# Holding two tile loads per stage until a column block of the next dense stage is done

## The chip, the cores and the metric

The program runs on the eight cores of one Trainium2 chip. Each core has five engines with instruction streams of their own: TensorE (PE; its weight loads are PEld), VectorE (DVE), ScalarE (ACT), GpSimd (POOL) and SyncE (SP). They meet through semaphores. SP and POOL issue the transfers, which all run on the core's 16 DMA engines; SP's and POOL's requests stand in separate queues. The metric is the device time of one execution in microseconds (us), that of the slowest core.

## The reference

One layer block over x of shape [2, 4096, 4096], in four steps, each added to x after a layernorm:

```
x = x + attention(layernorm(x)) @ Wo           # 32 query heads, one key/value head, ALiBi, causal
x = x + ffn(layernorm(x))
x = x + layernorm(x) @ weight.T + bias
x = x + ffn(layernorm(x))

def ffn(x):                                    # x as 4 streams of 1024 columns
    x_norm = x * rsqrt(mean(x * x) + eps)
    H_res  = sinkhorn(x_norm @ W_res.T + base) # 4x4 per token, 50 rounds
    H_pre, H_post = softmax(...), softmax(...) # 4 each per token
    H_res  = (1 - g) * I + g * H_res
    y      = sum_n(H_pre[n] * x[n]) @ W_branch # 1024 x 1024
    return H_res @ x + H_post * y              # the mixing of the streams
```

## The kernel before

Each core owns 1024 tokens: eight tiles of 128 tokens by 4096 columns. The first half of the span (to about 1140 us) projects keys, values and queries and does the attention. The change is in the second half.

**Dense stages.** Stages 0 and 1 multiply the attention output with Wo, for tiles 0 to 3 and 4 to 7; stages 2 and 3 do the third step of the layer for the same two halves. A stage has eight column blocks of 512 columns. A block is 16 groups of eight 128x128x512 matmuls (line 931): four slices of the weights (`wsl`, 1 MB each, four buffers, `w4` = 0 to 3) by four tiles (`t`), each tile in its own PSUM bank `psm`. The usual order takes all four tiles with slice 0, then with slice 1 and so on, so slice buffers come free one per four groups. Block 0 of stages 2 and 3 goes the other way, all four slices for tile 0, then for tile 1: there each slice is held until the last tile's turn. After the fourth slice of a tile `s_mm` goes up by one, so a finished block counts 4. In stages 2 and 3 a one-row matmul (line 936) adds the bias row `brow`.

VectorE evicts each result into `xs` by adding the old x (line 1485), ScalarE copies and squares it for the statistics (lines 1204, 1209), and TensorE transposes and multiplies it for the logits of the ffn (lines 955, 972).

**SP's queue** (`sync_program`). For each block in turn: four loads of `xs` (and in stages 2 and 3 of `brow` ahead of them), the four weight slices of the next block as their buffers come free, then the four stores of this block's results to DRAM. All this stands in one order on one queue.

**The ffn** of a finished stage q runs beside the matmuls of stage q + 1 as "quarter" q (quarters 0 to 2; the last runs after stage 3 in another way). VectorE starts with the row sums (line 1513), the logits, and the fifty Sinkhorn rounds on small tiles (lines 1612 to 1628). Then come the quarter's four tiles `t16` = 4q to 4q + 3. Each is loaded from DRAM whole (2 MB) into one of three buffers `xbuf`, VectorE sums the streams (lines 1664, 1671), ScalarE makes the first terms (line 1231) and `xp_bf` (line 1241), TensorE transposes it (line 981) and multiplies with W_branch (line 1049), VectorE mixes (lines 1689, 1701), and in quarters 0 and 1 the tile is normalised for stages 2 and 3.

**What sets the order.** The order on TensorE, VectorE and ScalarE is fixed when the program is written out: `merge` takes steps of four lists by their due times (`PLAN`, `mm_due` and their like), so an eviction of a dense block has its place between two given Sinkhorn rounds. The loads and stores of `xbuf` are issued by POOL, in the order of the loop at the end of `gpsimd_program` (load_in, store_out): the loads of a quarter's first two tiles follow each other, and the third load comes after the first store. A load waits for its rows to be stored by SP (`d_xst`), for the buffer's last store (`d_xo`), and in quarters 0 and 1 for the normalisation that reads the buffer (`s_na`).

Of the kernel before, what the change touches and what calls it, by code (L numbers as in the profile page):

```python
# [244 lines left out]
def build_program(debug=False):  # L245
# [161 lines left out]
    def sem(name):  # L407
        return top.enter_context(nc.semaphore(name))
# [52 lines left out]
    s_mm = sem("s_mm")  # L461
# [50 lines left out]
    def in_slot(t16):  # L512
        return (2 * t16) % 3

    def out_slot(t16):
        return (2 * t16 + 1) % 3
# [4 lines left out]
    def stores_of_slot(t16):  # L521
        return sum(1 for u in range(t16 + 1) if out_slot(u) == out_slot(t16))
# [101 lines left out]
    def gpsimd_program(g):  # L624
# [89 lines left out]
        def load_in(t16):  # L714
            q, u = t16 // 4, t16 % 4
            src = x1_d if q < 2 else x3_d
            tile = 4 * (q % 2) + u

            g.wait_ge(d_xst[u], 16 * 4 * (q + 1))
            g.wait_ge(d_xst[u + 4], 16 * 4 * (q + 1))  # L720
            if t16 >= 2:
                g.wait_ge(d_xo[out_slot(t16 - 2)], 16 * stores_of_slot(t16 - 2))
            if 2 <= t16 < 10:
                g.wait_ge(s_na, 2 * (t16 - 1))
            g.dma_start(xbuf[:, in_slot(t16), :], src[128 * tile:128 * (tile + 1), :]
                        ).then_inc(d_xb[in_slot(t16)], 16)

        def store_out(t16):
# [5 lines left out]
                        ).then_inc(d_xo[out_slot(t16)], 16)  # L734

        load_in(0)
        load_in(1)
        for q in range(3):
            store_out(4 * q)
            load_in(4 * q + 2)  # L740
            store_out(4 * q + 1)
            load_in(4 * q + 3)
            store_out(4 * q + 2)
            store_out(4 * q + 3)
            if q < 2:
                load_in(4 * q + 4)
                load_in(4 * q + 5)
# [1147 lines left out]
```

## Time and profile before

| | us |
|---|---|
| runs | 2314.37 median of 3 (2312.54 to 2445.22) |
| profiled execution | 2312.75 |
| its span (first to last instruction, core 5, the slowest) | 2311.2 |
| spans of cores 0 to 7 | 2296.6, 2305.8, 2302.5, 2290.7, 2301.4, 2311.2, 2297.1, 2303.9 |
| TensorE busy | 2152.0 (93% of the span) |
| VectorE busy | 1553.8 (67%) |
| ScalarE busy | 1130.3 (49%) |
| POOL busy | 194.4 (8%) |
| moved by DMA | 462.79 MB, 200 GB/s on average |
| `xbuf` loads: 12 of 2048 KB | 12.7 from issue to landing (median) |
| `wsl` loads: 64 and 64 of 1024 KB | 7.8 and 8.3 (median) |

The mean granted TensorE clock is 0.981 to 0.986 of full speed on all cores. A timeline row reads: start and duration in us, engine, line, operation, what is written and read, how many instructions were merged into the row, and in brackets how long the engine stood idle just before and which engine or transfer released it. In the second half on core 5, stage 1 runs from about 1365 us, stage 2 from about 1629 us and stage 3 from about 1903 us to about 2177 us.

### The profile page before, as it was taken

How to read it: one execution, taken by the hardware profiler on the slowest of the kernel's cores; microseconds unless marked ns; L12 is line 12 of the kernel's file. 1: busy time of each engine (PE TensorE's matmuls, PEld its weight loads, DVE VectorE, ACT ScalarE, POOL GpSimd, SP SyncE). 2: the span in 40 equal slices, each digit the busy share in tenths (PEclk: the TensorE clock that was granted, in tenths of full speed). 3: DMA queues.
4: the chain of work that ended last, by engine and by line, in shares of the span. 5: the costliest groups of instructions: out<-in, count | busy, mean ns of one | idle time of the engine just before them, and what ended most of it. 6: DMA issues, size and time to landing. Idle time of an engine off the chain costs nothing.

```text
span 2311.2 us, 49424 instructions; the slowest of 8 cores (2290.7 to 2311.2 us)
## 1 busy us (share of the span) xinstructions
PE 2152.0 (93%) x18272; PEld 1306.1 (57%) x18272; DVE 1553.8 (67%) x3025; ACT 1130.3 (49%) x1568; POOL 194.4 (8%) x335
## 2 busy tenths in 40 slices
PE   3899999999999999999899999999999999999785
PEld 3788655667776777766554444444444444444332
DVE  5899545567777777777310038987588857886287
ACT  4788533455666666666432232465325652342340
POOL 1132211111111111100000000000000000000100
PEclk9999999999999999999999999999999999999887
DMA  9999688889999999999767777698867868688566
GB/s 253 317 318 321 121 122 113 120 124 120 120 117 120 121 125 123 122 107 111 202 201 218 219 233 261 191 301 274 264 211 235 286 212 285 201 258 282 169 253 257
DMA packets 177834, 462.79 MB, mean 200 GB/s; under 512 B 11616, under 2 KB 11904, under 8 KB 165504
## 3 DMA queue, kind: packets, MB, share of 16 engines
q0 software_dynamic: 58336, 163.86, 43.6%
q1 hardware_dynamic: 119264, 295.77, 40.1%
q8 instruction: 151, 2.47, 0.4%
q14 instruction: 83, 0.68, 0.1%
HBM read 489.22 MB, written 144.71 MB: 274 GB/s over the span
## 4 chain that ended last, share of the span: by engine, by line
PE 75%; DVE 10%; DMA 7%; issue 4%; ACT 3%; SPq 0%; DVEq 0%; ACTq 0%; POOLq 0%
PE psm L931 31%; PE psq L829 18%; PE pss L854 7%; PE pv L870 7%; DMA xt<-xq 3%; DVE probs L1472 2%; PE pskv L815 2%; PE psy L1049 2%; PE pskv L812 2%; PE psT L794 2%; PE psD L1033 1%; PE psF L955 1%; DMA wsl<-wo_bf_d 1%; ACT q_bf L1166 1%; DVE Tb L1623 1%
## 5 line engine op out<-in xcount | busy, mean ns | idle before, releaser
L931 PE MATMUL psm<-wsl,actT 128*128 128x512 bf16 x4096 | 925.0, 380 | 6.6 <-DMA wsl<-wbt_bf_d 3.8
L1472 DVE TENSOR_TENSOR probs<-pss,mask 128x1024 f32<-128x1024 f32 (+6 forms) x585 | 534.0, 938 | 189.7 <-PE pss L854 167.4
L931 PEld LDWEIGHTS psm<-wsl,actT 128*128 128x128 bf16 x4096 | 389.6, 98 | 454.6 <-issue 23.4
L1188 ACT ACTIVATE probsT<-probs 128x1024 bf16<-128x1024 f32 (+1 forms) x436 | 454.4, 1046 | 367.0 <-DVE probs L1472 359.4
L829 PE MATMUL psq<-lnT_own,wq_bf 128*128 128x512 bf16 x2048 | 507.3, 380 | 7.2 <-DMA wq_bf<-wq 4.6
L870 PEld LDWEIGHTS pv<-vt,probsT 128*128 128x128 bf16 x3446 | 228.1, 98 | 106.5 <-issue 21.9
L1485 DVE TENSOR_TENSOR xs<-psm,xs 128x512 f32<-128x512 f32 x128 | 87.4, 686 | 295.7 <-PE psm L931 194.0
L870 PE MATMUL pv<-vt,probsT 128*128 128x129 bf16 x3446 | 268.9, 220 | 15.9 <-ACT probsT L1188 7.1
L854 PE MATMUL pss<-q_bf,kfm 128*128 128x128 bf16 x3446 | 264.5, 219 | 16.6 <-ACT q_bf L1166 7.8
L1204 ACT ACTIVATE xb<-xs,nm 128x512 bf16<-128x512 f32 x128 | 92.1, 720 | 375.5 <-DVE xs L1485 374.5
L829 PEld LDWEIGHTS psq<-lnT_own,wq_bf 128*128 128x128 bf16 x2048 | 184.6, 98 | 160.4 <-issue 10.9
L854 PEld LDWEIGHTS pss<-q_bf,kfm 128*128 128x128 bf16 x3446 | 210.4, 98 | 23.5 <-issue 22.2
L1689 DVE SCALAR_TENSOR_TENSOR xbuf<-xbuf,cf 128x1024 f32<-128x1024 f32 x144 | 175.1, 1277 | 0.0
L1422 DVE BATCH_NORM_STATS2 bn<-xt 128x6 f32<-128x512 f32 x256 | 155.8, 678 | 26.4 <-DMA xt<-xq 24.8
L638 POOL DMA_DIRECT2D wq_bf<-wq x128 | 68.2, 540 | 469.4 <-PE psq L829 460.1
L1139 ACT ACTIVATE ln_bf<-xt,mbcol,rcol 128x2048 bf16<-128x2048 f32 x64 | 103.2, 1662 | 0.5 <-POOL mbcol L643 0.5
L1218 ACT COPY xbT<-psF 128x1024 bf16<-128x1024 bf16 x64 | 64.0, 1000 | 68.3 <-PE psF L955 61.3
L1209 ACT ACTIVATE sqj<-xs,nm 128x512 bf16<-128x512 f32 x128 | 90.5, 707 | 0.0
L794 PE MATMUL psT<-ident,ln_bf 128*128 128x128 bf16 x1024 | 64.3, 222 | 21.0 <-ACT ln_bf L1139 20.6
L1231 ACT ACTIVATE xbuf<-xbuf,bi,cf 128x1024 f32<-128x1024 f32 x48 | 56.6, 1233 | 35.0 <-DMA xbuf<-x_d 20.8
L794 PEld LDWEIGHTS psT<-ident,ln_bf 128*128 128x128 bf16 x1024 | 60.1, 99 | 21.2 <-issue 21.1
L1049 PE MATMUL psy<-wbr_s,xpT 128*128 128x512 bf16 x256 | 60.0, 389 | 5.7 <-ACT xpT L1248 5.7
(169 smaller groups left out, 1710.2 us busy)
## 6 DMA issues: line engine op xcount, KB each, us to landing
wsl<-wo_bf_d SPq DMA_DIRECT2D x64, 1024.0 KB, 7.8
wsl<-wbt_bf_d SPq DMA_DIRECT2D x64, 1024.0 KB, 8.3
xt<-xk SPq DMA_DIRECT2D x48, 1024.0 KB, 9.9
wq_bf<-wq POOLq DMA_DIRECT2D x128, 256.0 KB, 10.1
wo_bf_d<-wo POOLq DMA_DIRECT2D x32, 1024.0 KB, 11.7
wbt_bf_d<-wbt POOLq DMA_DIRECT2D x32, 1024.0 KB, 20.7
x_d<-xs SPq DMA_DIRECT2D x128, 256.0 KB, 9.0
xbuf<-x_d POOLq DMA_DIRECT2D x12, 2048.0 KB, 12.7
```

Source lines behind the costliest of these rows:

```text
L794: ins = pe.transpose(psT[fg][:, ff, :], ln_bf[:, n % 2, 128 * f:128 * (f + 1)], ident[:])
L829: ins = pe.matmul(banks[half][:], wq_bf[slot_of(quarter)][:, f % 8, :], lnT_own[:, f, 512 * half:512 * (half + 1)], start=(f == 0), stop=( ...
L854: ins = pe.matmul(pss[n % 2][:, 128 * k:128 * (k + 1)], kfm[:, 128 * kc:128 * (kc + 1)], q_bf[:, h % 2, 128 * i:128 * (i + 1)], start=True ...
L870: ins = pe.matmul(pv[pg % 2][:, i % 2, :], probsT[:, n % 3, 128 * k:128 * (k + 1)], vt[:, kc, :], start=(b == 0), stop=(b == min(NW[h], 4 ...
L931: ins = pe.matmul(psm[t][:], actT[st % 2][:, f, 128 * t:128 * (t + 1)], wsl[k % 4][:, ff, :], start=(f == 0), stop=(f == NF - 1 and st < 2))
L1049: ins = pe.matmul(psy[:, 512 * half:512 * (half + 1)], xpT[:, c, :], wbr_s[:, c, 512 * half:512 * (half + 1)], start=(c == 0), stop=(c == 7))
L1139: act.activation(ln_bf[:, n % 2, c0:c1], xt[:, n % 3, c0:c1], AF.Identity, bias=mbcol[:, n % 2:n % 2 + 1], scale=rcol[:, n % 2:n % 2 + 1]) ...
L1188: act.activation(probsT[:, n % 3, 0:w], probs[:, n % 2, 0:w], AF.Exp, scale=SLOPES[h]).then_inc(s_ex, 1)
L1204: act.activation(xb[:, p, t % 2, :], xs[:, e % 8, :], AF.Identity, bias=nm[:, tile:tile + 1], scale=1.0, accum_out=sum1[:, st % 2, t, cb:c ...
L1422: ins = v.bn_stats(bn6[:, n % 2, g8, :], xt[:, n % 3, 512 * g8:512 * (g8 + 1)])
L1472: ins = v.tensor_tensor(probs[:, n % 2, 128 * pos:128 * (pos + cnt)], pss[n % 2][:, 128 * pos:128 * (pos + cnt)], mask[:, 128 * b:128 * (b ...
L1689: v.scalar_tensor_tensor(dst, xbuf[:, in_slot(t16), 1024 * j:1024 * (j + 1)], cf[:, u, 4 * i + j:4 * i + j + 1], dst, ALU.mult, ALU.add).t ...
```

## The change

The first two loads of each quarter (`u` 0 and 1) get one more wait. Load `u` of quarter q waits until stage q + 1 has finished its first (`u` = 0) or second (`u` = 1) column block. This touches six loads: tiles 0, 1, 4, 5, 8 and 9. Each engine issues the same instructions in the same order as before; only the waits ahead of these six differ.

```diff
@@ gpsimd_program, load_in(t16) @@
             if 2 <= t16 < 10:
                 g.wait_ge(s_na, 2 * (t16 - 1))
+            if u < 2:
+                g.wait_ge(s_mm, 4 * (8 * (q + 1) + 1 + u))
             g.dma_start(xbuf[:, in_slot(t16), :], src[128 * tile:128 * (tile + 1), :]
                         ).then_inc(d_xb[in_slot(t16)], 16)
```

## Rows read from the trace of the kernel before

**Rows 1.** Page, part 4: the chain that ended last, by engine

```profile
PE 75%; DVE 10%; DMA 7%; issue 4%; ACT 3%; SPq 0%; DVEq 0%; ACTq 0%; POOLq 0%
```

**Rows 2.** Timeline of POOL on core 5, stages 1 and 2

```profile
1373.25 1.13 POOL L725 DMA_DIRECT2D xbuf<-x_d  x2 [285.59 <-DMA x_d<-xs]
...
1636.96 1.22 POOL L725 DMA_DIRECT2D xbuf<-x_d  x2 [32.79 <-DMA x_d<-xs]
```

**Rows 3.** Busy by window: PE, PEld, DVE, ACT, POOL, clock, DMA share, GB/s

```profile
1370.00:1400.00 30.00, 27.16 (x133) 12.47 (x132) 23.20 (x98) 8.32 (x28) 1.10 (x2) 0.95 0.99 313
```

**Rows 4.** Source view of line 549: slices issued at 1372.7 and at 1406.4 us

```profile
L549 SPq DMA_DIRECT2D wsl<-wo_bf_d x1: 377/377/377, 1372.7 to 1372.7; - x1
...
DMA to landing us min/median/max: 23.2/23.2/23.2
...
DMA to landing us min/median/max: 8.0/8.0/8.0
```

**Rows 5.** Timeline of TensorE on core 5, stage 1

```profile
1396.23 2.75 PE L931 MATMUL psm<-wsl,actT 128*128 128x512 bf16 x8 [2.84 <-DMA wsl<-wo_bf_d]
...
1476.29 0.61 PE L981 MATMUL psF<-ident,xp_bf 128*128 128x128 bf16 x8 [0.84 <-ACT xp_bf L1241]
```

**Rows 6.** Timeline of TensorE on core 3, stage 1

```profile
1385.84 1.89 PE L931 MATMUL psm<-wsl,actT 128*128 128x512 bf16 x8 [1.93 <-DMA wsl<-wo_bf_d]
...
1464.22 0.61 PE L981 MATMUL psF<-ident,xp_bf 128*128 128x128 bf16 x8 [0.83 <-ACT xp_bf L1241]
```

**Rows 7.** Timeline of VectorE on core 5: start of quarters 0 and 1, block 1's eviction

```profile
1367.03 0.19 DVE L1513 TENSOR_REDUCE nd<-sum 128x4 f32<-128x32 f32 x1 [2.36 <-ACT sqj L1209]
...
1422.22 0.69 DVE L1485 TENSOR_TENSOR xs<-psm,xs 128x512 f32<-128x512 f32 x1 [2.19 <-PE psm L931]
...
1631.05 0.19 DVE L1513 TENSOR_REDUCE nd<-sum 128x4 f32<-128x32 f32 x1 [2.36 <-ACT sqj L1209]
```

**Rows 8.** Timeline of VectorE on core 3: start of quarters 0 and 1

```profile
1357.56 0.19 DVE L1513 TENSOR_REDUCE nd<-sum 128x4 f32<-128x32 f32 x1 [2.37 <-ACT sqj L1209]
...
1618.99 0.19 DVE L1513 TENSOR_REDUCE nd<-sum 128x4 f32<-128x32 f32 x1 [2.37 <-ACT sqj L1209]
```

**Rows 9.** Timeline of TensorE on core 5, stage 2, blocks 0 and 1

```profile
1635.31 1.89 PE L931 MATMUL psm<-wsl,actT 128*128 128x512 bf16 x8 [0.37 <-DMA wsl<-wbt_bf_d]
1638.56 0.37 PE L936 MATMUL psm<-brow,onesb 1*128 1x512 bf16 x1 [1.36 <-DMA brow<-bias_bf_d]
...
1662.10 1.89 PE L931 MATMUL psm<-wsl,actT 128*128 128x512 bf16 x8 [1.18 <-DMA wsl<-wbt_bf_d]
...
1668.62 3.62 PE L931 MATMUL psm<-wsl,actT 128*128 128x512 bf16 x16
```

**Rows 10.** Waits of TensorE on core 5, 1130 to 2311 us: total, times, longest

```profile
PE psm L931 <- DMA wsl<-wbt_bf_d: 3.8, 4, 1.5
...
PE psm L936 <- DMA brow<-bias_bf_d: 2.8, 2, 1.4
```

**Rows 11.** Timeline of VectorE on core 5, stage 2, an eviction of block 0

```profile
1646.44 0.69 DVE L1485 TENSOR_TENSOR xs<-psm,xs 128x512 f32<-128x512 f32 x1 [1.17 <-PE psm L936]
```

**Rows 12.** Timeline of ScalarE on core 5: first use of tile 0

```profile
1469.70 4.64 ACT L1231 ACTIVATE xbuf<-xbuf,bi,cf 128x1024 f32<-128x1024 f32 x4 [5.37 <-DVE bi L1654]
```

**Rows 13.** Source view of line 725: the two loads of stage 1, of stage 2

```profile
DMA to landing us min/median/max: 16.8/20.0/23.1
...
DMA to landing us min/median/max: 12.8/14.9/17.0
```

**Rows 14.** Source view of line 549: slice 1 of block 1 in stage 2

```profile
L549 SPq DMA_DIRECT2D wsl<-wbt_bf_d x1: 370/370/370, 1657.2 to 1657.2; - x1
...
DMA to landing us min/median/max: 8.1/8.1/8.1
```

**Rows 15.** DMA queues, 1630 to 1700 us: packets, MB, share of 16 engines

```profile
q1 hardware_dynamic: 7012, 13.55, 64.8%
q0 software_dynamic: 288, 4.19, 15.8%
```

## The prediction, made before the changed kernel ran

> **What bounds the kernel now.** I read the chain of waits first: three quarters of the span hang on TensorE [rows 1], and the page puts its largest share on the dense matmuls of line 931. Against a bound of that kind an edit to the loads can only win where TensorE stands still for a transfer, so I then read, in the order of time, POOL's issues, the idle stretches before TensorE's rows, and what the DMA engines did in them. The three pairs of loads that the change touches are issued back to back right at the start of stages 1, 2 and 3 (the dense stages are 0 to 3): at 1373.25 and 1636.96 us on core 5, the slowest [rows 2], and stage 3 repeats stage 2.
>
> In stage 1 the pair does harm. The DMA engines are full (0.99 over 30 us, 313 GB/s) [rows 3]. The first slice of column block 1, issued at 1372.7 us, takes 23.2 us to land, where the same slice one block later takes 8.0 us [rows 4]. TensorE has finished block 0 at 1396.23 - 2.84 = 1393.4 us and stands 2.84 us, and the next eight matmuls take 2.75 us instead of 1.89, at a granted clock that falls in that stretch [rows 5]. Core 3 has the same wait, 1.93 us, without the slow matmuls [rows 6].
>
> Is that wait on the path? While TensorE works through stage 1, VectorE runs the fifty Sinkhorn rounds of the quarter before, with the evictions of blocks 0 and 1 put between them at fixed places, and TensorE needs its result at the first stream transposes (line 981). I take the distance from VectorE's first instruction of the quarter (L1513) to that transpose. Core 5: 1476.29 - 1367.03 = 109.26 us. Core 3: 1464.22 - 1357.56 = 106.66 us [rows 5, 6, 7, 8]. On core 5 VectorE waited 2.19 us for TensorE's block 1 on the way [rows 7]; and on both cores TensorE waits another 0.83 or 0.84 us for ScalarE at the transpose. So TensorE's loss counts only as far as it makes VectorE wait. 106.66 us is VectorE's own length, since core 3 lost 1.93 us on TensorE and still sits there. From the transpose to the stage's end both cores take the same, 154.76 and 154.77 us (1631.05 - 1476.29, 1618.99 - 1464.22): what is won by 1476 us stays won.
>
> In stage 2 and 3 block 0 goes through its four slices in 7 us each, tile by tile, and frees them only at its end. TensorE has three short waits per stage there: 0.37 for a slice, 1.36 for the bias row, and 1.18 for block 1's first slice in stage 2 [rows 9]; over both stages 3.8 us for slices and 2.8 us for the bias row [rows 10]. VectorE waits for TensorE there [rows 11], so these count in full.
>
> **The change, part by part.** No instruction is added on a computing engine, moved or removed; the six loads (2 MB each) get one more wait on POOL. Behind a waiting load in POOL's order stand only the other load of the pair and the store of its first tile, and that tile is first touched at 1469.70 us in stage 1 [rows 12]: nothing else is held up.
>
> *Stage 1, before.* Both loads leave block 0. The 4.2 MB cost the slice 23.2 - 8.0 = 15.2 us [rows 4], which is 276 GB/s; without them it lands near 1381 us, 12 us before it is needed. TensorE's 2.84 us and the 0.86 us of slow matmuls go. On core 5 what is won is 109.26 - 106.66 = **2.6 us**; the other 1.1 us turns into a longer wait of TensorE for ScalarE's xp_bf at the transpose (0.84 becomes about 2 us). That is the late thing next.
>
> *Stage 1, after.* One load comes at the end of block 0 and one at the end of block 1, about 29 us on. By the same measure 2.1 MB cost a slice at most 7.6 us: 8.0 + 7.6 = 15.6 us, against the 20.7 us that a slice had in this stage (1372.7 to 1393.4). Hidden, with 5 us to spare. The tiles are needed from 1469.70 us on [rows 12]; even if each took the 23.1 us of today's slowest [rows 13] they would be in by 1393 + 23 = 1416 and 1422 + 23 = 1445 us. Stages 2 and 3 have the same rounds before the first tile is touched, so the same slack.
>
> *Stages 2 and 3, block 0.* The first slice wait (0.37) ends before the loads are issued, 1635.3 against 1636.96 us, and stays. The bias row was needed at 1638.56 - 1.36 = 1637.2 us, and the loads, issued at 1636.96, overlap only its last 1.6 us. Between 0 and the whole 1.36 us can go; since the load must start up first I am nearer to 0 and take 0.2 us per stage. The wait of 1.18 us at 1662.10 is not the loads' work: the second was issued at about 1637.7 and landed 17.0 us later [rows 13], at 1654.7 us; the slice could be issued only when its buffer was free, three groups of 1.8 us before the block's end at 1660.9, at 1655.5. Zero.
>
> *Stages 2 and 3, block 1.* This is the cost. Block 1's four slices are issued one after each of the last four groups of block 0, and the first of the two loads now starts among them, at 1662.10 - 1.18 = 1660.9 us. The second slice, issued at 1657.2, landed 8.1 us later at 1665.3 [rows 14] and is first read by the second group of the row at 1668.62 [rows 9], at about 1670.5 us: 5.2 us to spare. Each later slice is needed four groups of 1.89 us, 7.6 us, after the one before, so this is the tightest. How much the load takes from it: in stage 1 the pair moved 4.2 MB in 23.1 us or so, 182 of 313 GB/s, 58%. If the slice keeps 42% of the engines from 1660.9 on, its last 4.4 us become 10.5 at the most, 1671.4, and with a part of the 4.4 us being a fixed delay, as little as half of it, 1667 to 1669. At the lower end no wait, at the upper 0.9 us. I take zero, since the load also has to start up. The second load comes some 30 us later, at the end of block 1, which has the order of stage 1 with one slice per four groups: hidden as there.
>
> Sum: the profiled execution took 2312.75 us (span 2311.2). 2312.75 - 2.6 - 0.4 = 2309.75, so **2310 us**. The median of the runs shown, 2314.37, is 1.6 us above the profiled one and the fastest is 2312.54; my number is the profiled one's, and a median could lie 1 to 2 us higher. The next core, core 1, has a span 5.4 us shorter (2305.8), so core 5 stays the slowest.
>
> **The rivals.**
>
> *B, slower.* The load goes ahead of the slices in block 1 of stages 2 and 3. Then the second slice is late by the full 7.6 us of 2.1 MB: 1672.9 against 1670.5, a wait of 2.4 us, and with a stretch of slow matmuls as in stage 1 0.9 us more. Two stages: 6.6 us, so 2309.75 + 6.6 = 2316. It decides from the point where the slice loses more than its 5.2 us. For it: the page's packets of the loads are large, 4.19 MB in 288, those of SP's queue small, 13.55 MB in 7012 [rows 15], so a turn each favours the load. Against it: 58% where both queues were full. The Trainium skill (DMA: Bandwidth & Descriptors, Queues, rings and completion order) says that a DMA engine takes turns between queues by whole packets; with packets of 14.5 and 1.9 KB that would give the load 88%, nearly case B, 1.5 us or more per stage. By that rule the sum would be about 2313; the 58% of stage 1 does not agree with it.
>
> *C, more gain.* The bias row's waits vanish, 2.8 us in all: about 2307. With every slice wait of the two stages gone too it would be 2303.5, but two of the four end before a load starts. For it: the order of issue. Against it: only 1.5 us of overlap.
>
> *D, nothing.* VectorE's own length is reached on core 5 in another way: its Sinkhorn rounds or the transposes slip, or another core, that gained nothing, ends last at the old time: 2313 to 2314.5. Against it: core 3's 106.66 us.
>
> *E, the loads come late* and ScalarE waits for them: excluded by 24 us of slack.
>
> **How the numbers follow.** Forecast 0.6 (2308 to 2312.5); B 0.2 (2313 to 2319); C 0.1 (2304 to 2308); D 0.1. Range 2306 to 2318: it leaves out half of C and the far end of B. About 2% (46 us) is what a measurement of this kernel can tell from no change; no case comes near: faster 0.01, same 0.97, slower 0.02, the rest for a mechanism that I don't see.
>
> **What would show it.** Right: no wait for a slice at the end of block 0 of stage 1; from L1513 to the transposes of line 981 106.7 us on every core; 2 us or more of wait there for xp_bf; loads issued at the end of blocks 0 and 1. Wrong: a wait of TensorE for `wsl` within block 1 of stages 2 or 3 (B), a bias row without a wait (C), VectorE's length above 107 us (D). The prediction falls if the chain from 1476 us on is not the rigid one of today.

## The result, and the profile after

| | before | after |
|---|---|---|
| median | 2314.1 us (2311.09 to 2445.22, 10 runs) | 2308.32 us (2304.11 to 2582.09, 10 runs) |
| ratio after / before | | 0.9973, 95% interval 0.9962 to 0.9984 |
| profiled execution | 2312.75 us | 2308.74 us |

The ratio is 6.2 us less, between 3.7 and 8.8 us; the forecast was 2.75 us less than the profiled 2312.75 (3.0 us by its terms, before rounding to 2310). A second timing of the same kernel (E5, below) gave 0.9975 (0.9964 to 0.9986), 5.8 us less. Ratios and the means quoted here leave out runs in which the cores of one die ran at a lower clock; medians and ranges of runs do not. Lines from 725 on are numbered two higher than in the kernel before (L931 is L933, L936 is L938, L981 is L983, L1485 is L1487, L1513 is L1515).

The spans of the cores after (the slowest is now core 1, where it was core 5):

```profile
core 0: 2298.2 us, clock 0.984
core 1: 2306.0 us, clock 0.980
core 2: 2302.8 us, clock 0.981
core 3: 2297.7 us, clock 0.983
core 4: 2300.2 us, clock 0.980
core 5: 2293.5 us, clock 0.984
core 6: 2302.7 us, clock 0.979
core 7: 2290.0 us, clock 0.987
```

**Stage 1.** The timeline of POOL on core 1 shows the two loads at the ends of blocks 0 and 1, held by TensorE as intended; [rows 2] had them together at the start of the stage:

```profile
1394.98 0.55 POOL L727 DMA_DIRECT2D xbuf<-x_d  x1 [306.00 <-PE psm L933]
1424.15 0.55 POOL L727 DMA_DIRECT2D xbuf<-x_d  x1 [28.61 <-PE psm L933]
```

The window view of core 1 (columns as in [rows 3]), first the time of block 0, then that of block 1. In block 0 the DMA engines have room, 0.66 where [rows 3] showed 0.99. The clock is 1.00; the 0.95 of [rows 3] comes from the few us behind the slice wait, which its window takes in (the last section has them), not from block 0 itself:

```profile
1365.00:1395.00 30.00, 29.50 (x161) 13.78 (x159) 19.71 (x85) 9.37 (x27) 0.01 (x1) 1.00 0.66 211
1395.00:1425.00 30.00, 30.00 (x167) 14.16 (x165) 26.52 (x108) 7.31 (x17) 1.08 (x2) 1.00 0.85 279
```

At the end of block 0 TensorE goes on without a wait (core 1; against the 2.84 us and the slow eight matmuls of [rows 5]):

```profile
1393.81 2.32 PE L933 MATMUL psm<-wsl,actT 128*128 128x512 bf16 x10
1395.97 0.61 PE L957 MATMUL psF<-ident,xb 128*128 128x128 bf16 x8
1396.41 3.62 PE L933 MATMUL psm<-wsl,actT 128*128 128x512 bf16 x16
```

Where does the time that VectorE's length does not give back go? I forecast one longer wait at the transposes. It is instead spread over the steps of blocks 1 and 2 in which ScalarE hands VectorE's evictions on, and the wait at the transposes is the old 0.83 us (TensorE, core 1):

```profile
1429.98 0.35 PE L974 MATMUL psL<-wrpp_bf,xbT 128*128 128x24 bf16 x8 [0.78 <-ACT xbT L1220]
...
1456.09 0.61 PE L957 MATMUL psF<-ident,xb 128*128 128x128 bf16 x8 [0.88 <-ACT xb L1206]
...
1460.68 0.35 PE L974 MATMUL psL<-wrpp_bf,xbT 128*128 128x24 bf16 x8 [0.53 <-ACT xbT L1220]
...
1474.64 0.61 PE L983 MATMUL psF<-ident,xp_bf 128*128 128x128 bf16 x8 [0.83 <-ACT xp_bf L1243]
```

**Distances.** From VectorE's first row of the quarter to those transposes, as in the prediction. On core 1 after it is 1474.64 - 1368.05 = 106.59 us, from this VectorE row and its fellow one stage on:

```profile
1368.05 0.19 DVE L1515 TENSOR_REDUCE nd<-sum 128x4 f32<-128x32 f32 x1 [2.36 <-ACT sqj L1211]
...
1629.41 0.18 DVE L1515 TENSOR_REDUCE nd<-sum 128x4 f32<-128x32 f32 x1 [2.36 <-ACT sqj L1211]
```

Read the same way on each core of each profiled run, this is the table on which the rest stands. "Distance" is that of stage 1, "length" the time between one quarter's first VectorE row and the next one's, mean of eight cores. The last two columns are idle time of TensorE in front of rows of stages 2 and 3, per stage and core (idle times above 0.3 us, mean of 16): for the bias row, and for the first slice of block 1. Two profiles of the same change (after, E5) differ by 0.5 us in stage 2's length and by 0.1 and 0.2 us in these two columns, so that smaller differences between single rows say nothing.

| run | distance, cores 0 to 7 | stage 1 length | stage 2 length | bias row | block 1's slice |
|---|---|---|---|---|---|
| before | 108.2 108.1 110.5 106.7 108.6 109.3 107.1 107.3 | 263.0 | 273.4 | 0.69 | 1.09 |
| after | 106.6 on all | 261.4 | 272.7 | 0.49 | 0.69 |
| E1 stage 1 only | 106.6 on all | 261.4 | 273.1 | 0.60 | 1.01 |
| E2 stages 2, 3 only | 107.5 106.6 110.1 108.3 109.5 109.0 110.8 109.4 | 263.7 | 273.4 | 0.64 | 0.63 |
| E3 both after block 0 | 106.6 on all | 261.4 | 278.4 | 0.56 | 0.78 |
| E4 early in block 0 | 106.6 on all | 261.4 | 274.7 | 0.85 | 1.16 |
| E5 the change again | 106.6 on all | 261.4 | 273.2 | 0.59 | 0.89 |
| E8 change, bias row ahead | 106.6 on all | 261.4 | 271.9 | 0 | 0.75 |
| E11 before, bias row ahead | 106.6 110.7 111.4 109.7 106.9 110.0 106.5 109.0 | 263.7 | 272.4 | 0 | 1.22 |
| E12 second load only | 106.5 to 106.6 | 261.4 | 273.5 | 0.74 | 0.99 |

**Stages 2 and 3.** TensorE's waits for transfers on core 1, 1130 us to the end (total, times, longest), where core 5 before had 3.8 us for slices and 2.8 us for the bias row [rows 10]:

```profile
PE psm L933 <- DMA wsl<-wbt_bf_d: 2.1, 2, 1.1
...
PE psm L938 <- DMA brow<-bias_bf_d: 1.4, 2, 0.7
```

The tightest place turned out to be another than I had named. Source view of line 549, core 1 before: the third slice of block 1 in stage 2, and the fourth:

```profile
L549 SPq DMA_DIRECT2D wsl<-wbt_bf_d x1: 359/359/359, 1654.6 to 1654.6; - x1
...
DMA to landing us min/median/max: 10.3/10.3/10.3
...
L549 SPq DMA_DIRECT2D wsl<-wbt_bf_d x1: 360/360/360, 1656.6 to 1656.6; - x1
...
DMA to landing us min/median/max: 12.8/12.8/12.8
```

The same two after, with the load of 2 MB issued at 1658.84 us:

```profile
L549 SPq DMA_DIRECT2D wsl<-wbt_bf_d x1: 360/360/360, 1656.3 to 1656.3; - x1
...
DMA to landing us min/median/max: 16.2/16.2/16.2
...
L549 SPq DMA_DIRECT2D wsl<-wbt_bf_d x1: 360/360/360, 1658.4 to 1658.4; - x1
...
DMA to landing us min/median/max: 17.3/17.3/17.3
```

The third slice lands at 1656.3 + 16.2 = 1672.5 us. The block began at 1659.33 us, and the 65th matmul, the first to read that slice, is at about 1675.1 us: 2.6 us to spare on this core. The second slice, issued at 1654.6 us, landed after 7.4 us, at 1662.0. Not every core had that room. In the six profiles in which stages 2 and 3 are those of the change (after, E2, E5, E7, E8, E10; 96 stages), TensorE waited for the third slice in three: 1.04 and 0.35 us on cores 2 and 4 of E2 and 0.34 us on core 2 of E5, all in stage 3. The longest (TensorE, E2, core 2, behind the 64th matmul of the block):

```profile
1948.12 4.04 PE L933 MATMUL psm<-wsl,actT 128*128 128x512 bf16 x17 [1.04 <-DMA wsl<-wbt_bf_d]
```

The DMA queues show how a load takes the engines from the slices (q0 carries POOL's loads, q1 SP's queue; packets, MB, share of 16 engines). First stage 1 before, core 5, 1384 to 1392 us; then stage 2 after, core 1, 1660 to 1661 us, the load issued but not yet moving, and 1664 to 1668 us:

```profile
q0 software_dynamic: 160, 2.34, 86.8%
q1 hardware_dynamic: 162, 0.32, 14.5%
...
q1 hardware_dynamic: 179, 0.35, 101.1%
...
q0 software_dynamic: 87, 1.43, 87.6%
q1 hardware_dynamic: 92, 0.18, 13.2%
```

The load issued at 1658.84 us moves nothing for some 4 us; its first packets are in the half us from 1663.0. Then both queues get nearly the same number of packets, 87 and 92, and as the load's are of 16 KB and the slices' of 2 KB, the load gets 89% of the bytes until its own are through. The loads themselves take 13.5 to 14.7 us (source view of line 727, core 1, stage 1 and stage 2), less than the 16.8 to 23.1 us of the stage 1 pair in [rows 13]:

```profile
DMA to landing us min/median/max: 13.8/14.3/14.7
...
DMA to landing us min/median/max: 13.5/13.8/14.0
```

### The profile page after: what moved, and what is told of

It reads as the page before. It is cut to its first block, busy times and chain, and to the rows that moved or that the text cites. A ratio compares the mean times of both kernels' runs of the same rounds, so it can differ in the third digit from the quotient of the medians.

```text
span 2306.0 us, 49430 instructions; the slowest of 8 cores (2290.0 to 2306.0 us)
## 1 busy us (share of the span) xinstructions
PE 2153.0 (93%) x18272; PEld 1305.8 (57%) x18272; DVE 1554.1 (67%) x3025; ACT 1130.5 (49%) x1568; POOL 194.4 (8%) x335
## 4 chain that ended last, share of the span: by engine, by line
PE 73%; DVE 13%; DMA 6%; issue 4%; ACT 3%; SPq 0%; DVEq 0%; ACTq 0%; POOLq 0%
PE psm L933 30%; PE psq L831 18%; PE pss L856 7%; PE pv L872 7%; DVE probs L1474 2%; DMA xt<-xk 2%; PE psy L1051 2%; PE psD L1035 1%; PE pskv L817 1%; PE pskv L814 1%; DVE bn L1424 1%; DMA xt<-xq 1%; DVE Tb L1625 1%; DVE ub L1623 1%; PE psT L796 1%
## 5 line engine op out<-in xcount | busy, mean ns | idle before, releaser
L933 PE MATMUL psm<-wsl,actT 128*128 128x512 bf16 x4096 | 923.3, 380 | 2.5 <-DMA wsl<-wbt_bf_d 2.1
L933 PEld LDWEIGHTS psm<-wsl,actT 128*128 128x128 bf16 x4096 | 389.0, 98 | 449.7 <-issue 17.6
L1487 DVE TENSOR_TENSOR xs<-psm,xs 128x512 f32<-128x512 f32 x128 | 87.3, 686 | 287.7 <-PE psm L933 191.5
L1233 ACT ACTIVATE xbuf<-xbuf,bi,cf 128x1024 f32<-128x1024 f32 x48 | 56.6, 1233 | 30.3 <-DMA xbuf<-x_d 16.2
## 6 DMA issues: line engine op xcount, KB each, us to landing
wo_bf_d<-wo POOLq DMA_DIRECT2D x32, 1024.0 KB, 14.7
```

Of the source, the lines that this page charges most:

```text
L933: ins = pe.matmul(psm[t][:], actT[st % 2][:, f, 128 * t:128 * (t + 1)], wsl[k % 4][:, ff, :], start=(f == 0), stop=(f == NF - 1 and st < 2))
```

## The experiments

Theory: stage 1's loads beside block 0 cost a wait for a slice, of which VectorE's own length hides a part; what is left is the gain. Rivals: the gain comes from stages 2 and 3; the distance is not set by VectorE; the order or the number of transfers matters, not their bytes. Shown in order of the question; E1 to E4 ran on one chip, E5 to E8 on a second, E9 to E12 on a third.

### E1 and E2: one half each

```diff
-            if u < 2:
+            if u < 2 and q == 0:     # E1: stage 1 only
+            if u < 2 and q > 0:      # E2: stages 2 and 3 only
```

> Only tiles 0 and 1 wait; the loads of quarters 1 and 2 start at once as before. Theory A (the gain is the slice wait at the end of block 0 of stage 1): every core takes 106.6 us from L1513 to the transposes of line 983 in quarter 0, stage 1 lasts 261.4 us on every core; the time is 3 to 6 us below before and within 1.5 us of the change. Theory B (stages 2 and 3 bring as much, since the slowest core gained 1 us in stage 2 and 3 in stage 3 between the two profiles): only half of the change's gain, 3 us or less below before, and stage 2 as long as before (mean over the cores 273.4 us).

> Only tiles 4, 5, 8 and 9 wait. Theory A: the slice wait of 2 to 4 us at the end of block 0 of stage 1 is back on every core, stage 1 lasts 261.4 to 265.3 us depending on the core, and the time is that of before within 1.5 us. Theory B: 3 us or more below before; stage 2 shorter than before by 0.8 us or more in the mean over the cores.

E1: 2310.52 us median, ratio 0.9984 (0.9963 to 1.0005), 3.7 us less. E2: 2310.01 us, 0.9994 (0.9982 to 1.0006), 1.4 us less. Neither is told from zero by its time alone, and together they make 5.1 us, near the whole. The traces are sharper. E1 has 106.6 us on all eight cores and stages 2 and 3 as before. E2 has the slice wait back on seven of eight cores; here its largest (TensorE, core 6), with the slow matmuls behind it:

```profile
1393.79 3.44 PE L933 MATMUL psm<-wsl,actT 128*128 128x512 bf16 x8 [4.56 <-DMA wsl<-wo_bf_d]
```

So stage 1 carries the larger part, and stages 2 and 3 a small one. E2's stage 2 is 273.4 us, as before, where theory B wanted it 0.8 us shorter: what stages 2 and 3 gain is seen in their waits for slices only, 0.63 against 1.09 us.

### E3 and E4: where the loads may start

```diff
-                g.wait_ge(s_mm, 4 * (8 * (q + 1) + 1 + u))
+                # E3: in stages 2 and 3 both loads right after block 0
+                g.wait_ge(s_mm, 4 * (8 * (q + 1) + 1 + (u if q == 0 else 0)))
```

```diff
-            if u < 2:
+            if u < 2 and q == 0:
                 g.wait_ge(s_mm, 4 * (8 * (q + 1) + 1 + u))
+            elif u < 2:              # E4: in stages 2 and 3 after the first tile of block 0
+                g.wait_ge(s_mm, 4 * 8 * (q + 1) + 1)
```

> As the change, but in stages 2 and 3 both loads start at the end of block 0, 4.2 MB among block 1's slices. In the change 2.1 MB made the third slice of block 1 land 5.9 us later than before (16.2 against 10.3 us) with 2.6 us left. If the delay goes with the bytes, 4.2 MB delay it by 11.8 us: TensorE waits about 3 us for it in block 1, in each of the two stages, plus about 1 us of slow matmuls where the wait is near 3 us; time 6 to 8 us above the change. Rival (SP's queue keeps a fair half while the loads run, and the loads only take longer): no new wait, time as the change.

> Stage 1 as in the change; in stages 2 and 3 both loads wait only for the first tile's result of block 0, about 7 us after the stage's start, so that they run in block 0, where the DMA engines have little else, and behind the bias row. Theory A: bias row waits no longer than in the change (0.3 to 0.7 us), no slice of block 1 delayed (third slice lands in about 10 us), first slice's wait unchanged at 0.3 to 1.5 us; time as the change within 1 us. Rival (the loads still run when block 1's first slice is issued, 17 us later): its wait grows to 2 us or more and the time is 2 us above the change.

E3: ratio 1.0043 (1.0027 to 1.0059), slower by 10 us: 5.0 us in stage 2 (278.4 against 273.4 before) and 4.6 in stage 3 (276.3 against 271.7). With 4.2 MB beside block 1 the third and fourth slices take twice as long (source view of line 549, core 6):

```profile
L549 SPq DMA_DIRECT2D wsl<-wbt_bf_d x1: 359/359/359, 1651.2 to 1651.2; - x1
...
DMA to landing us min/median/max: 23.2/23.2/23.2
...
L549 SPq DMA_DIRECT2D wsl<-wbt_bf_d x1: 360/360/360, 1653.3 to 1653.3; - x1
...
DMA to landing us min/median/max: 24.7/24.7/24.7
```

That is 12.9 and 11.9 us more than core 1 before; one load made it 5.9 and 4.5 us more. In stage 2 TensorE then waits 2.5 to 4.6 us in block 1 or for the first slice of block 2 on every core. This is the mechanism of rival B at twice the bytes: the room that the change leaves is real and small. E4: ratio 0.9990 (0.9977 to 1.0004), stage 2 274.7 us, with the widest waits of the table for the bias row and the second widest for block 1's first slice. Loads started in mid-block 0 are no better there than at its start; neither of the two expectations came true in full. For the bias row this says more: these loads can be issued only when tile 0 has had its bias row, so they cannot have delayed it, and its wait is the widest all the same.

### E5: the change again

> The change once more, on the chip that also runs the other kernels of this call. Theory A (stage 1's slice wait is all of the gain): 2 to 4 us below before, stage 1 at 261.4 us on all cores, mean of stage 2 at 273 and of stage 3 at 271 to 272 us as before. Rival (the first timing of the change, 6 us, is the true size and something outside stage 1 gives half of it): 5 to 7 us below before.

2305.39 us against 2310.29 us, ratio 0.9975 (0.9964 to 0.9986). The mean over the cores' spans fell from 2299.42 to 2296.62 us, 2.8 us, but the mean of the slowest core's from 2308.55 to 2302.91, 5.6 us.

### E6, E7, E9 and E10: is it VectorE that hides a part?

E6 and E7 leave out rounds 1 to 4 of the Sinkhorn loop in quarters 0 and 1, of the kernel before and of the change:

```diff
                 yield PLAN[(q, ("sink", it))]
+                if q < 2 and 1 <= it <= 4:
+                    continue
```

> The kernel before with 4 of the 49 short Sinkhorn rounds left out in quarters 0 and 1 (part of the computation is missing). A round is 1.64 us, so VectorE's own length falls by 6.6 us. Theory A (VectorE bounds stage 1 at 106.6 us and hides 1.9 us of TensorE's lost time): with VectorE out of the way the distance from L1513 to the transposes is TensorE's own 104.7 us plus the whole slice wait (and its slow matmuls) on each core: 106.5 to 109.5 us. Stage 2 is TensorE's already: 271.1 us plus its waits, unchanged. Rival (the 106.6 us are TensorE's own order, not VectorE's): the distance stays 106.6 us or more on every core, with the same values as before.

> The change with the same 4 Sinkhorn rounds left out in quarters 0 and 1. Theory A: the small waits for VectorE and ScalarE in blocks 1 and 2 (0.8, 0.9 and 0.5 us in the change) mostly go and the distance falls from 106.6 to about 104.7 us on every core, the same on all, so the change is worth 2 to 4 us in stage 1 here where it is 0 to 3 with the full rounds. Stage 2 unchanged. Rival: still 106.6 us.

They did not settle it. The distance stayed: 106.4 us on all cores of E7 and 106.4 to 112.3 us in E6 (E7: 2306.94 us, ratio 1.0001, 0.9972 to 1.0030; E6 2309.51 us in a single run). The four rounds all lie ahead of block 0's eviction at 23 us after the quarter's start, where VectorE waits for TensorE anyway; the cut was made in the wrong place. E9 and E10 cut eight rounds behind it:

```diff
                 yield PLAN[(q, ("sink", it))]
+                if q == 0 and it in (34, 35, 36, 37, 38, 39, 40, 41):
+                    continue
```

> The kernel before with eight of the fifty Sinkhorn rounds (34 to 41) left out in quarter 0, between the evictions of blocks 1 and 2 of stage 1; its output is not the reference's. Eight rounds are 13.1 us of VectorE. Theory (from block 0's eviction on VectorE's own length sets the distance from its first instruction of the quarter to the transposes, 106.6 us, and hides 1.9 us of TensorE's loss): with VectorE out of the way TensorE's length sets it, and it loses the whole slice wait: about 103.6 to 105 us plus each core's wait and its slow matmuls, so 105.5 to 109 us, different from core to core. Rival (the distance is set by something other than VectorE's length): 106.6 to 110.5 as before.

> The change with the same eight rounds left out in quarter 0. Theory: without a slice wait TensorE's own length is the distance; the small waits of TensorE for ScalarE that the change left (0.77, 0.88, 0.53 and 0.83 us on core 1) are what can go at most, 3.0 us, so 103.6 us at the least and about 104.5, the same on all cores, and below the kernel before with the same cut by the full wait of each core, 1.9 to 4 us with slow matmuls. Rival: 106.4 to 106.6 as before the cut, then VectorE's length was not what held it.

E10: 103.8 us on every core, 2.8 us less, and of the waits for ScalarE only the first (0.77 us) is left. E9: 106.9, 108.5, 107.5, 104.4, 110.9, 104.9, 109.0 and 105.4 us on cores 0 to 7, three of them below the floor of 106.6 us. The smallest and the largest, cores 3 and 4, at the end of block 0:

```profile
1382.38 1.46 PE L931 MATMUL psm<-wsl,actT 128*128 128x512 bf16 x6 [1.44 <-DMA wsl<-wo_bf_d]
```

```profile
1392.18 3.57 PE L931 MATMUL psm<-wsl,actT 128*128 128x512 bf16 x8 [5.04 <-DMA wsl<-wo_bf_d]
```

Cores 3, 5 and 7 waited 1.44, 1.86 and 2.43 us and have 104.4, 104.9 and 105.4 us: each 103.0 plus its wait. That is the 103.8 of E10 without the 0.77 us for ScalarE, which any of these waits covers. With the eight rounds gone the slice wait counts in full.

With all fifty rounds it doesn't. Before, cores 0 and 1 waited 3.47 and 3.34 us with full-speed matmuls behind, and have 108.17 and 108.07 us: 104.7 plus the wait. At 106.6 us the floor sets in, so VectorE hides 106.6 - 104.7 = 1.9 us of the loss, as I had read from core 3 [rows 6]; and from block 1's eviction on it is VectorE's length again, since the cut of rounds behind that eviction takes another 1.7 us off (104.7 to 103.0). For times: E9 2308.53 us, ratio 0.9994 (0.9980 to 1.0007); E10 2307.2 us in a single run.

### E8 and E11: the bias row

The one-row load of `brow` for block c stands behind the stores of block c - 1 in SP's queue. Both kernels issue it ahead of them; E8 is the change with that, E11 the kernel before with that.

```diff
             if k % 4 == 3:
+                if 16 <= c + 1 < 32:
+                    load_bias(c + 1)     # the brow load, taken out of load_xs
                 store_xs(c)
```

> The change, and on SP's queue the bias row of a block is loaded ahead of the four stores of the block before it, not behind them. Theory A (TensorE-bound stages 2 and 3, each wait counts in full): the wait for the bias row (0.4 to 1.9 us per stage in the change) goes, stages 2 and 3 become shorter by it, 1 us or so for both, VectorE now waits for xs only; time 1 us below the change, which the timing can hardly tell. Rival (what is queued before the bias row was not its delay, it is the fixed time of a small transfer): the wait stays.

> The kernel before with only the bias row moved ahead of the stores, all loads as before. Theory (a wait of TensorE in stages 2 and 3 counts in full, whoever causes it; the bias row waits because it queues behind the stores): stage 2 falls by the 1.3 us that it fell on the change (273.4 to 272.1), stage 1 keeps its slice wait (distance 107 to 110.5), time 1.3 to 2.6 us below before, about 2311. Rival (the loads that are issued at the start of the stage delay the bias row): part of its wait stays, 0.3 us or more on most cores, and stage 2 falls by under 0.7 us.

In both no core waits for the bias row any more. E8: stage 2 271.9 us against E5's 273.2; 2303.92 us, ratio 0.9966 (0.9946 to 0.9986), 7.9 us below the kernel before. E11: stage 2 272.4 us against 273.4, ratio 0.9981 (0.9951 to 1.0010). Stage 3 is 271.0 us in both E5 and E8, and 269.9 in E11 against 271.7 before, so the lengths scatter by as much as these waits are worth. With the loads in their old place the row came in time, so it was the place in SP's queue and not the loads that made TensorE wait; this is why the change took hardly anything from these waits, and E4 agrees. TensorE on core 5 of E11, waits for transfers: no row for `brow`, the others stay:

```profile
PE psm L935 <- DMA wsl<-wbt_bf_d: 5.6, 4, 1.8
PE psm L935 <- DMA wsl<-wo_bf_d: 3.6, 1, 3.6
```

E8 has the lowest time of all. Its mean, 2303.94 us, is only 0.5 us below E5's 2304.45, so that it beats the change is not shown by the time; that it beats the kernel before is.

### E12: half the bytes

```diff
-            if u < 2:
+            if u == 1:
                 g.wait_ge(s_mm, 4 * (8 * (q + 1) + 1 + u))
```

> Only the second load of each pair waits (for block 1); the first is issued at the start of the stage as before. Half the bytes lie beside block 0. Theory (a slice is delayed by the bytes of the loads, 15.2 us by 4.2 MB, so some 7.6 us by 2.1 MB, and it has 20.7 us in stage 1): no slice wait at the end of block 0 of stage 1, 106.6 us on all cores, stages 2 and 3 within 0.5 us of the change's 272.7 and 271.8, time within 2 us of the change. Rival (what hurts in stage 1 is a load beside the first slice as such, not the 4.2 MB): waits of 1 us or more come back there, distance above 107 us on several cores, and the time is near before's.

106.5 to 106.6 us on all cores, ratio 0.9985 (0.9969 to 1.0001), stage 2 273.5 us. With one load issued at 1365.1 us on core 6, the first slice of block 1 takes

```profile
L549 SPq DMA_DIRECT2D wsl<-wo_bf_d x1: 377/377/377, 1365.5 to 1365.5; - x1
...
DMA to landing us min/median/max: 16.5/16.5/16.5
```

16.5 us where I had worked out 15.6 and where the pair made it 23.2 [rows 4]. The DMA engines are still 0.92 busy in those 30 us, yet there is no wait. Bytes in front of the need decide, not whether a load lies beside the slice. Stages 2 and 3 keep their old waits for block 1's slice (0.99 us), and stage 2 is 0.8 us longer than after the change, not within the 0.5 us that I expected.

## Why the prediction was right, and where it missed

**The mechanism of stage 1** held: the slice wait and the slow matmuls are gone, the distance is 106.6 us on every core (forecast 106.7), and E1, E2 and E12 tie it to the 4.2 MB beside block 0. That core 5 would stay the slowest did not hold: it is core 1 in the profile after, with 2306.0 us against 2293.5 of core 5, and the slowest core changes from one execution to the next.

**The size was too small**, 2.75 us against 6.2 (3.7 to 8.8) and 5.8 (3.2 to 8.3). That the median after, 2308.3, is still within 2 us of 2310 is in part luck: I counted from a profiled execution 1.4 us below the median before, and the median after is not 1 to 2 us above its profiled execution, as I had allowed, but 0.4 below. Term by term:

- *Stage 1, forecast 2.6.* That was core 5 of one execution, and its working is whole: 2.84 us of wait and 1.7 of slow matmuls less 1.9 hidden make 2.66; only that I had the slow matmuls at 0.86 and so the part that reappears at 1.1 us. Taking each core's excess over 106.6 out of its span, in the four profiled runs that still have the wait and all rounds (before, E2, E6, E11), lowers the mean core by 1.6, 2.3, 1.8 and 2.3 us and the slowest by 2.7, 3.0, 2.6 and 3.5. About 2.9 us on the slowest core, so this term was a little small.
- *Block 1's first slice in stages 2 and 3, forecast 0.* This is the step that failed. I reasoned that the slice could not be issued before its buffer was free and that the second load had landed by then. In the seven profiles (E6, E7, E9 and E10, which the table leaves out, counted in) with loads at or in block 0 of stages 2 and 3 the mean wait is 1.12 us per stage (0.99 to 1.24), in the seven without them 0.76 us (0.63 to 0.92). So 0.36 us per stage, 0.7 us in all, and not nothing. A part of it may be something else: the waits for block 0's own first slices, of which I had said that they end before the loads are issued, differ between the same groups by 0.43 against 0.25 us. What passes it on is argued only: the pair holds up the loads and stores that stand in SP's order, and the slice is issued behind them.
- *The bias row, forecast 0.2 per stage.* 0.1 us by the same two groups (0.72 against 0.61, E8 and E11 left out), but the groups overlap (0.60 to 0.85 and 0.49 to 0.87), and E4 and E11 put this wait down to SP's queue: no run shows that the loads' part is more than nothing.

Sum: 2.9 + 0.7 + 0.2 = 3.8 us, which both intervals hold and my 2.75 does not. Without the bias row's 0.2 it is 3.6, at the edge of the first. **What stays open** is the rest, some 2 us. It is not in the mean core: that fell 2.8 us in E5 (standard error 0.6), as the terms give (2.0 + 0.9). The gap between the slowest core and the mean fell, from 9.1 to 6.3 us in E5 (standard errors 0.7 and 0.4). Unequal slice waits explain about 0.9 us of that, 2.9 less 2.0. But E1 takes the same waits away and kept a gap of 8.3 us against 8.1, and E2 had 7.5. Neither half closes it alone, and the numbers of runs do not settle it.

**Where the time would reappear** was wrong. I forecast 2 us or more at the transposes; it stayed 0.83 us, and three waits of 0.78, 0.88 and 0.53 us stand in blocks 1 and 2 instead. TensorE meets ScalarE there earlier than at line 983. The sum did not hang on it. E10 shows that they are VectorE's length: without eight rounds all but the first vanish.

**Stages 2 and 3, block 1:** nearly no wait there (0.34 to 1.04 us in three stages of 96), where I forecast none, and for another slice than I watched. I gave the second slice 5.2 us of room and called it the tightest, since each later one is needed 7.6 us after the one before. That rule left out that a later slice is also issued later and lies wholly beside the load. It was the third, with 2.6 us on core 1 and less than nothing on core 2 of E2.

**The share of the engines** was a second wrong step, and it came out harmless by the load's late start. I took 58% for the load, its bytes over the time from issue to landing, and used that against rival B. But that time holds some 4 us in which the load moves nothing, and a slower start and end. Where both queues have work it takes 88% of the bytes (2.34 of 2.66 MB in stage 1 before, 1.43 of 1.61 MB in stage 2 after). By the turn of whole packets that the Trainium skill gives (DMA: Bandwidth & Descriptors, Queues, rings and completion order) it would be 88% as well, an estimate from packets of 14.5 and 1.9 KB. The trace agrees, with 160 packets of one queue beside 162 of the other; that the 58% spoke against this rule was my misreading. The second slice was spared because it had landed, at 1662.0 us, before the load's first packets at 1663, and not because the slices kept 42%.

**Rival B** had the share and the mechanism right; what it had wrong is the slice that is hit and the size. One load costs the third and fourth slices of block 1 5.9 and 4.5 us, against 8.5 us of room (2.6 left and 5.9 used), so only a few cores waited, and up to 1 us. It takes E3's two loads to make it cost 5 us per stage. A slice issued together with a load lost 8.5 us (E12, 16.5 against the 8.0 of [rows 4]), near the 7.6 that I had for 2.1 MB. **Rival C** (2307) is as near to the times as my 2310 (nearer to the median 2308.3, farther from the profiled 2308.74), but the bias row's waits, which it let vanish, are still there. **Rivals D and E** are out: every core lost its excess, and no engine waited for one of the six tiles. ScalarE waits for two other tiles of the last quarter, 16.2 us on core 1 after, as it did before (19.1 us there).

## What to carry to other kernels

A bulk load whose first use is far away belongs where the next transfers have the most room, and room is measured in bytes ahead of the need: here the same 4.2 MB cost next to nothing when spread one per block, 3 us in front of block 1's first slice, and 10 us when both stood beside block 1 of two stages. Work out the room with the load's own course: here 2 to 5 us of nothing, then most of the engines until its bytes are through. Bytes over the time from issue to landing hide both. When an engine's stall is partly hidden by another engine's program, measure the floor by shortening that program behind the last point at which the two meet, not ahead of it. And where the time is that of the slowest of eight cores, read the excess over the floor on all eight in more than one execution before it is put into a sum.

## What the runs showed of the hardware that I had not expected

- **A load of 2 MB on POOL's queue moves nothing for 2 to 5 us, and then takes some 88% of the bytes from SP's queue.** From issue to the first packets it was 4.2 us on core 1 after (1658.84 to 1663.0), between 4 and 5 us in stage 1 before (core 5) and in stage 3 of E2 (core 2), and 2 to 3 us on core 6 of E12. The rows stand above, under stages 2 and 3.
- **The clock behind a slice wait fell on some cores and not on others, and where it fell it cost 1.4 to 2.8 us on top of the wait.** With full-speed matmuls behind it (eight in 1.89 us) stood waits of 0.62 to 3.54 us; with eight in 2.33 to 3.57 us stood waits of 2.18 to 5.04 us; the wait of one core does not tell which. Core 5 before, 2 us after 2 us from the restart at 1396.23 us; the granted clock (third number from the end) passes through 0.50 of full speed, which is the lower of the two levels, 1.2 of 2.4 GHz:

```profile
1396.00:1398.00 2.00, 1.77 (x7) 0.78 (x8) 1.76 (x8) 1.23 (x4) 0.00 (x0) 0.78 0.93 294
1398.00:1400.00 2.00, 2.00 (x12) 1.22 (x11) 1.76 (x8) 0.03 (x1) 0.00 (x0) 0.50 1.07 371
1400.00:1402.00 2.00, 2.00 (x9) 0.86 (x8) 1.75 (x8) 0.98 (x1) 0.00 (x0) 0.87 1.05 288
```

  It goes on for longer than the eight matmuls that I counted. From the distances: core 5 before 109.26 - 104.7 - 2.84 = 1.7 us, where I had 0.86; core 2 before 110.46 - 104.7 - 4.05 = 1.7; core 4 of E9 110.88 - 103.0 - 5.04 = 2.8; core 4 of E2 109.55 - 104.7 - 3.44 = 1.4.
- **A transfer of 1 KB took some 6 us to arrive behind four stores of 256 KB.** The bias row of stage 2, issued at 1629.7 us on core 1 after the change, let TensorE go on at 1635.93 us. Issued 8.4 us ahead of its use, as in E8, it costs nothing:

```profile
1635.93 0.37 PE L938 MATMUL psm<-brow,onesb 1*128 1x512 bf16 x1 [0.64 <-DMA brow<-bias_bf_d]
```
